# Mixture of experts in a long chain of layers: routed experts computed on tiles of their chosen tokens instead of on all tokens

**Profile.** The page is one execution under the profiler, slowest core; times in us unless marked ns, Lnnn a source line. Parts: engine busy times, 40 slices in busy tenths (PEclk is TensorE's granted clock), DMA queues, the critical chain, the costliest instruction groups (busy, mean ns, idle before and its releaser), DMA issues. The chain is left out here.

```text
span 552.4 us, 9356 instructions
## 1 busy us (share of the span) xinstructions
PE 481.0 (87%) x3151; PEld 336.7 (61%) x3151; DVE 382.8 (69%) x1366; ACT 267.5 (48%) x817; POOL 155.4 (28%) x185
## 2 busy tenths in 40 slices
PE   3920699999988999988888899989999999889977
PEld 2300699898544566776557456757666666567945
DVE  4799978935775566854687678855445556789776
ACT  2798377620524666633246346641222221778643
POOL 4999993030233600001202631111000000020042
PEclk9865569999999999999789999999999999989999
DMA  7104000000373000000011400000000000000001
GB/s 264 63 1 152 1 2 3 1 1 14 141 304 133 1 2 1 2 2 1 0 28 40 118 0 1 2 1 2 1 1 0 1 0 2 0 2 0 2 1 38
DMA packets 8453, 18.37 MB, mean 33 GB/s; under 512 B 1171, under 2 KB 6611, under 8 KB 7894
## 3 DMA queue, kind: packets, MB, share of 16 engines
q1 hardware_dynamic: 8406, 17.78, 9.1%
HBM read 15.99 MB, written 1.79 MB: 32 GB/s over the span
## 5 line engine op out<-in xcount | busy, mean ns | idle before, releaser
L212 POOL TENSOR_SCALAR rtmp<-mv 128x4 f32<-128x4 f32 x18 | 4.4, 245 | 237.4 <-DVE mv L191 206.8
L1879 PEld LDWEIGHTS bank<-arenaA,arenaB 128*128 128x128 f32 x320 | 38.7, 192 | 8.4 <-issue 6.9
L1941 DVE TENSOR_TENSOR arenaB<-xt,bank 128x512 f32<-128x512 f32 x26 | 17.9, 687 | 34.9 <-PE bank L1864 32.1
L1890 ACT ACTIVATE xt<-bank 128x512 f32<-128x512 f32 x26 | 15.5, 598 | 54.3 <-PE bank L1863 53.2
L1863 PE MATMUL bank<-xnT,arenaA 128*128 128x512 f32 x80 | 41.1, 595 | 0.7 <-ACT xnT L270 0.7
L1864 PE MATMUL bank<-xnT,arenaA 128*128 128x512 f32 x80 | 40.9, 592 | 0.0
L263 PE MATMUL bank<-in_ctx 128*128 128x512 f32 (+2 forms) x124 | 40.3, 454 | 0.0
L1879 PE MATMUL bank<-arenaA,arenaB 128*128 128x128 f32 x320 | 38.8, 275 | 0.0
L1100 DVE TENSOR_REDUCE nmax<-bank 128x1 f32<-128x512 f32 x32 | 20.5, 684 | 13.2 <-PE bank L1043 13.2
L263 PEld LDWEIGHTS bank<-in_ctx 128*128 128x128 f32 x124 | 20.0, 196 | 13.4 <-issue 12.8
L1864 PEld LDWEIGHTS bank<-xnT,arenaA 128*128 128x128 f32 x80 | 15.2, 190 | 19.1 <-issue 19.1
(11 more groups left out here) (485 smaller groups left out, 1297.0 us busy)
## 6 DMA issues: line engine op xcount, KB each, us to landing
arenaA<-in_moe_dram SPq DMA_DIRECT2D x1, 3840.0 KB, 11.4
in_dft<-in_dft_dram SPq DMA_DIRECT2D x1, 2048.0 KB, 7.5
in_dft<-in_head_dram SPq DMA_DIRECT2D x1, 2048.0 KB, 7.6
arenaA<-in_l_dram SPq DMA_DIRECT2D x1, 2048.0 KB, 15.9
vw_scratch<-in_dft SPq DMA_DIRECT2D x32, 38.5 KB
arenaB<-vw_scratch SPq DMA_DIRECT2D x2, 576.0 KB, 4.9
in_rows<-in_rows_dram SPq DMA_DIRECT2D x1, 842.5 KB, 6.8
in_ctx<-in_ctx_dram SPq DMA_DIRECT2D x1, 653.0 KB, 5.4
```

What stands on the lines that cost most here:

```text
L1879: ins = nc.tensor.matmul(bank[4 + m % 2][:, q4 * P:(q4 + 1) * P], hid2[:, m % 2, c, q4 * P:(q4 + 1) * P], w[:, 2 * HE + c * P:2 * HE + (c ...
L1890: nc.scalar.activation(sil2[n % 3], bank[n % 2][:], ACT.Silu).then_inc(silu_ready, 1)
L1941: Vv.tensor_tensor(hid2[:, m % 2, c, :], sil2[n % 3], bank[2 + n % 2][:], ALU.mult).then_inc(hid_ready, 1)
```

**Old kernel.**

- median of 3 runs: 552.3 us (551.21 to 554.57)
- span of the profiled execution: 552.4 us
- TensorE (PE) busy: 481.0 us, 87%
- VectorE (DVE) busy: 382.8 us, 69%
- ScalarE (ACT) busy: 267.5 us, 48%
- GpSimd (POOL) busy: 155.4 us, 28%
- first and last start of an expert's up product: 364.5 and 472.2 us
- share of the chain that ended last: L1863, L1864, L1879: 6%, 6%, 6%

**Computes.**

```python
def _L2_ffn_ref(x, router_w, expert_bias, w1, w3, w2, sw1, sw3, sw2):
    E, NSH, TOPK = (8, 2, 2)
    def _ffn(x, w1, w2, w3):                       # 128 -> 256 -> 128
        return jax.nn.silu(x @ w1.T) * (x @ w3.T) @ w2.T
    xf = x.reshape(-1, d)                          # 1024 x 128
    for i in range(sw1.shape[0]):
        shared = shared + _ffn(xf, sw1[i], sw2[i], sw3[i])
    logits = xf @ router_w.T + expert_bias
    rw, sel = jax.lax.top_k(logits, TOPK)
    rw = jax.nn.softmax(rw, axis=-1)
    combine = jnp.einsum('tk,tke->te', rw, jax.nn.one_hot(sel, E))
    def body(acc, ew):
        e1, e3, e2, cw = ew
        return (acc + cw[:, None] * _ffn(xf, e1, e2, e3), None)
    out, _ = jax.lax.scan(body, jnp.zeros_like(xf), (w1, w3, w2, combine.T))
    return (out + shared).reshape(bs, sl, -1)
x = x + _L2_xattn_ref(ctx_768, _layernorm(x), ...)
x = x + _L2_ffn_ref(_layernorm(x), ...)
x = x + _L3_xattn_ref(_layernorm(x), ctx_768, ...)
```

**Modification.** Only the two shared experts are still computed for all tokens, in four steps. For the routed ones, each batch has 15 tiles of 128 rows. TensorE ranks the choices with products against a triangular matrix, VectorE makes a slot of each choice and an expert of each tile, GpSimd scatters the rows of the normalised tokens to a buffer in DRAM (8 indirect DMAs a batch), SyncE loads the buffer in four pieces a batch. TensorE turns each tile, multiplies it by the weights of its expert, whose place it takes from a register, turns the hidden tile and multiplies again; the results are stored to DRAM, and GpSimd gathers them by token (8 indirect DMAs a batch). VectorE weighs and adds them. The norm of batch 0 and the first scores of the last attention now follow the tiles, and the norm of batch 1 stands in the middle of the last attention. The router of batch 0 moves into the end of the attention before. The scratch in DRAM is filled once near the start. The diff, cut to its core:

```diff
+TILES = (2 * S + NE * (P - 1)) // P
+TILE_GROUPS = [(4 * g, min(4 * g + 4, TILES)) for g in range(-(-TILES // 4))]
...
+            sp.wait_ge(bias_rows, 48)
+            for b in range(NB):
+                sp.dma_start(A[f"xs_scratch{b}"].rearrange("(p j) d -> p (j d)", p=P), A["moe"][:, 0:TILES * D]).then_inc(bias_rows, 16)
...
+                if n == NT + 1:
+                    vec_route_scores(dve, st, 0)
+                if n == NT + 2:
+                    vec_route_places(dve, st, 0)
...
-        LATER = tuple(range(NE)) + (NE + 1,)
-        STEPS2 = [(NE, 0), (NE, 1)] + [(e, 0) for e in LATER] + [(e, 1) for e in LATER]
-        FIRST_DONE = 1 + len(LATER)
-        TURN_AT, AHEAD3 = 30, {32: (0, 0), 33: (0, 1), 34: (0, 2), 35: (1, 2), 36: (1, 0), 37: (1, 1)}
-        TURN8 = (0, 7)
...
+        SHARED = [(NE, 0), (NE + 1, 0), (NE, 1), (NE + 1, 1)]
+        NSTEP = 2 * len(SHARED)
+        AHEAD3 = [(0, 0), (0, 1), (0, 2), (1, 2), (1, 0), (1, 1)]
+        TURN8 = (1, 7)
+        LG_AT = (2, 7)
...
+        def pe_rank(pe, b):
+
+            pe.wait_ge(*past(oh_ready, b + 1))
+            o = bank[6 + b][:, 0:OHW]
+            nc.tensor.matmul(o, V["before"], oh[:, b, OH:OH + OHW], start=True, stop=False)
+            for d in range(1, 9):
+                ins = nc.tensor.matmul(o, V["avg"], oh[:, b, OH - NE * d:OH - NE * d + OHW], start=False, stop=(d == 8))
+            ins.then_inc(rank_mm[0], 1)
+
+        def pe_turn_tiles(pe, g):
+
+            pe.wait_ge(*past(xs_in[g % 4], 16 * (g // 4 + 1)))
+            if g == 1:
+                pe.wait_ge(*past(slot_ready, NB))
+            if g >= 2:
+                pe.wait_ge(*past(xsT_ready, g - 1))
+            i0, i1 = GROUPS2[g]
+            for i in range(i0, i1):
+                ins = nc.tensor.transpose(bank[6 + g % 2][:, (i - i0) * P:(i - i0 + 1) * P], xs[:, i, :], ident)
+            ins.then_inc(xs_turned[0], 1)
...
         def pe_moe(pe):
-            for n in range(4 * NX + 2):
-                if n == 0:
-                    pe.wait_ge(ln_T, NB * 6 + 1)
-                    pe.wait_ge(*loaded["moe"])
-                if n == 2:
+            off = []
+            for n in range(NSTEP + 2):
+                if n == 1:
+                    pe_rank(pe, 0)
+                if n == 3:
                     pe_turn(pe, ln_done, NT * 8, xn, [1], TURN8)
-                    pe.wait_ge(ln_T, NB * 6 + 2)
                 if n == 4:
-                    for t in range(NT):
-                        ins = nc.tensor.matmul(bank[7][:, t * NE:(t + 1) * NE], xnT[:, t * P:(t + 1) * P], V["router"], start=True, stop=True)
-                    ins.then_inc(lg_mm, 1)
-                if n < 4 * NX:
-                    (e, b), c = STEPS2[n // 2], n % 2
+                    pe_logits(pe, 1)
+                if n == 7:
+                    pe_rank(pe, 1)
+                if n < NSTEP:
+                    (e, b), c = SHARED[n // 2], n % 2
...
+                if n == NSTEP:
+                    off.extend(pe_offsets(pe, 0))
+                    off.extend(pe_offsets(pe, 1))
+                if n == NSTEP + 1:
+                    pe_turn_tiles(pe, 0)
...
+        def pe_offsets(pe, b):
+
+            pe.wait_ge(*past(woff_ready, b + 1))
+            return nc.values_load_multi_w_load_instructions(woff[0:1, b, 0:TILES], engines=(mybir.EngineType.PE,),
+                                                            min_val=0, max_val=(NE - 1) * WE)[1]
+
+        def pe_tiles(pe, off):
+
+            for i in range(NT2 + 2):
+                if i < NT2:
+                    g = OF2[i]
+                    i0 = GROUPS2[g][0]
+                    if i == i0:
+                        pe.wait_ge(*past(xsT_ready, g + 1))
+                    if i < 2:
+                        pe.wait_ge(hid_ready, NSTEP)
+                    else:
+                        pe.wait_ge(*past(tile_hid, i - 1))
+                    nc.tensor.matmul(bank[i % 2][:], xsT[:, g % 2, (i - i0) * P:(i - i0 + 1) * P], V["moe"][:, bass.ds(off[i], 2 * HE)],
+                                     start=True, stop=True).then_inc(tile_up[0], 1)
+                    if i == i0 + 1 and g + 1 < NG2:
+                        pe_turn_tiles(pe, g + 1)
+                t = i - 2
+                if t >= 0:
+                    g = OF2[t]
+                    t0 = GROUPS2[g][0]
+                    pe.wait_ge(*past(tile_hT, t + 1))
+                    if t == t0:
+                        if g < 2:
+                            pe.wait_ge(moe_added, len(SHARED) - 1 + g)
+                        else:
+                            pe.wait_ge(*past(ys_ready, g - 1))
+                    for c in range(2):
+                        ins = nc.tensor.matmul(bank[4 + g % 2][:, (t - t0) * P:(t - t0 + 1) * P], hTs[:, t % 2, c * P:(c + 1) * P],
+                                               V["moe"][:, 2 * HE + c * P:NE * WE][:, bass.ds(off[t], P)], start=(c == 0), stop=(c == 1))
+                    ins.then_inc(tile_down[0], 1)
+                t = i - 1
+                if 0 <= t < NT2:
+                    pe.wait_ge(*past(tile_hid, t + 1))
+                    for c in range(2):
+                        ins = nc.tensor.transpose(bank[2 + t % 2][:, c * P:(c + 1) * P], hids[:, t % 2, c * P:(c + 1) * P], ident)
+                    ins.then_inc(tile_turned[0], 1)
+            pe_turn(pe, ln_done, NT * 9, xn, [0], TURN3)
+            for s, (t, i) in enumerate(AHEAD3):
+                pe_scores3_ahead(pe, s, t, i)
...
+        def act_ys(act, g):
+
+            act.wait_ge(*past(tile_down, GROUPS2[g][1]))
+            if g >= len(TILE_GROUPS):
+                act.wait_ge(*past(ys_stored, 16 * len(TILE_GROUPS)))
+            w = (GROUPS2[g][1] - GROUPS2[g][0]) * P
+            nc.scalar.copy(ys[:, g % 4, 0:w], bank[4 + g % 2][:, 0:w]).then_inc(ys_ready[0], 1)
+
+        def act_tiles(act):
+
+            act_xsT(act, 0)
+            for i in range(NT2 + 2):
+                if i < NT2:
+                    act.wait_ge(*past(tile_up, i + 1))
+                    if i >= 3:
+                        act.wait_ge(*past(tile_hid, i - 2))
+                    nc.scalar.activation(sils[:, i % 3, :], bank[i % 2][:, 0:HE], ACT.Silu).then_inc(tile_silu[0], 1)
+                    if i - 1 in FIRST2 and OF2[i] + 1 < NG2:
+                        act_xsT(act, OF2[i] + 1)
+                if i - 2 in LAST2:
+                    act_ys(act, LAST2[i - 2])
+            act_turned(act, 7, which=[0], banks=TURN3)
...
+        def pool_scatter(pool, b):
+
+            pool.wait_ge(*past(slot_ready, b + 1))
+            pool.wait_ge(bias_rows, 48 + 16 * NB)
+            for k in range(2):
+                for q4 in range(TB):
+                    g = k * TB + q4
+                    nc.gpsimd.indirect_dma_start(out=A[f"xs_scratch{b}"], out_offset=bass.IndirectOffsetOnAxis(ap=slot[:, b, g:g + 1], axis=0),
+                                                 in_=xn[:, b * TB + q4, :], in_offset=None).then_inc(scattered[b], 16)
+
+        def pool_gather(pool, b):
+
+            pool.wait_ge(*past(ys_stored, 16 * (b + 1) * len(TILE_GROUPS)))
+            if b:
+                pool.wait_ge(*past(x_routed, 1))
+            for k in range(2):
+                for q4 in range(TB):
+                    g = k * TB + q4
+                    nc.gpsimd.indirect_dma_start(out=back[b][:, g, :], out_offset=None, in_=A[f"ys_scratch{b}"],
+                                                 in_offset=bass.IndirectOffsetOnAxis(ap=slot[:, b, g:g + 1], axis=0)
+                                                 ).then_inc(back_second if k else back_first, 16)
+
+        def sync_tiles(sp):
+
+            sp.wait_ge(pv2_mm, NT)
+            for b in range(NB):
+                sp.wait_ge(scattered[b], 16 * 2 * TB)
+                if b:
+                    for g in range(len(TILE_GROUPS)):
+                        sp.wait_ge(*past(xs_in[g], 16))
+                for g, (i0, i1) in enumerate(TILE_GROUPS):
+                    sp.dma_start(xs[:, b * TILES + i0:b * TILES + i1, :], A[f"xs_scratch{b}"][i0 * P:i1 * P, :].rearrange("(j p) d -> p j d", p=P)
+                                 ).then_inc(xs_in[g][0], 16)
+            for g, (i0, i1) in enumerate(GROUPS2):
+                b = g // len(TILE_GROUPS)
+                sp.wait_ge(*past(ys_ready, g + 1))
+                if g == len(TILE_GROUPS):
+                    sp.wait_ge(*past(ys_stored, 16 * g))
+                sp.dma_start(A[f"ys_scratch{b}"][(i0 - b * TILES) * P:(i1 - b * TILES) * P, :].rearrange("(j p) d -> p j d", p=P),
...
+                             ys[:, g % 4, 0:(i1 - i0) * P].rearrange("p (j d) -> p j d", d=D)).then_inc(ys_stored[0], 16)
...
+        def vec_route_slots(dve, st, b):
 
             Vv = nc.vector
-            dve.wait_ge(lg_exp, 1)
-            st.link(Vv.tensor_scalar(wb[:], e2x[:], 1.0, None, ALU.add))
-            st.link(Vv.reciprocal(wa[:], wb[:]))
```

(154 more changed lines are left out.)

213 lines of the change are left out of this document (123 added, 90 removed).

**After the run.** About level: a run takes 0.44% less time than it did.

The changed kernel takes 550.6 us (549.2 to 552.9, 11 runs) against 552.6 us for the kernel before on the same chip. The ratio is 0.9956, 95% interval 0.9934 to 0.9977: 0.4% faster, about 2 us, where 15 us were forecast. The time itself stands just inside the forecast range of 522 to 551 us; an outcome within 1% had been given a chance of 0.09. The profiled execution spans 548.8 us (552.4 before).

What follows compares the result with a forecast made beforehand. TensorE was taken to bound the kernel: 97 us of steps removed, 60 us of tiles added, 37 us left, less 22 us given back, 15 us gained: 537 us, 8 times in 10 between 522 and 551.

Steps and rivals of the forecast that it cites:

- The saving: Routed expert steps replaced by tiles: sixteen steps of 6.0 us removed, 97 us; thirty tiles added, 60 us; 37 us left.
- The entry: Before the tiles: ranking and thirty register loads on TensorE, about 3 us given back.
- The exit: Behind the tiles: norm of batch 0 and six early score pieces no longer woven into expert steps; TensorE waits some 10 us.
- The middle: Middle of the last attention: batch 1 returns, gather hidden, but moments, power, norm and turn exposed, 7 us.
- The feared way to no gain: Both ends of the tiles: sixteen scatters and gathers, 2.5 us of GpSimd each, outlast their cover; run ends near 558 us.
- The clock term: TensorE after the gaps at entry, exit and middle: a lower clock, 2 us given back.

**Why the prediction was wrong.**

**The main cause.** Tiles save TensorE 30.7 us (16 steps of 5.22 us against 52.8 us for thirty tiles), and TensorE then works or stands for 29 us where it did neither before. The costliest place is the entry: thirty weight offsets, one register load each, all ahead of the first tile. With the expert of each tile fixed in the program, so that no register is loaded and the choice made on chip is left out, the gap of 9.3 us shrank to 1.4 us and the time fell by 2.0%, some 11 us by the timed ratios. With these loads and both exposed norms taken away, the norms made without the routed rows, the kernel took 531.5 us, 0.9605 of the kernel before, 22 us less. So the saving is real and was nearly all given back.

The sum by the trace is 30.7 us saved, less 4.0 of ranking, 9.3 of gap and 1.9 of low clock behind it at the entry to the tiles, 7.5 at the exit from them and 6.3 in the middle of the next attention: 1.7 us. Measured were 2 us by the medians and 3.6 us between the two profiled executions.

**The saving was mis-sized.** The prediction had 6.0 us a step, from three busy sums that overlap. The starts in the trace give 5.22 us. It had 97 us removed and 60 us added; it was 83.5 and 52.8. Both terms were too large, the difference, 37 against 30.7, by 6 us.

**The entry was mis-sized, the step that failed worst.** "About 3 us" for ranking and thirty register loads turned out as 4.0 us of ranking products (twice 2.0 us) and 9.3 us of gap: 13.3 us. No row had a price for a register load. Of the gap, 1.4 us stayed with no load at all, a wait for the offsets. Moving half of the loads into the tiles showed 0.40 us for one in the block ahead of them, and 0.11 us for one between products. The Trainium skill, on its page "Runtime: NRT & Kernel Launch", section "Instruction fetch mechanics", puts a register load from HBM at about 200 ns; these come from on-chip memory and cost twice that here, so by this case the measured number is the one to use.

**The exit was right in place and 2.5 us too large.** 10 us of waiting were forecast for the norm of batch 0 and the early scores behind the tiles. From the last tile product to the first turn of probabilities the changed kernel takes 14.8 us, where the kernel before had 7.3 us for the same work (turn 0.44, six pieces 4.1, rest 2.7): 7.5 us. Only 3 us of it are more waiting. The turn took 1.24 us, and the six pieces from 457.75 to 465.74 us, 8.0 us, at a granted clock of 0.65; VectorE's reductions and shifts of the same pieces run beside them from 459.7 to 466.5 us, and no run separates the two. Taking that norm during the tiles gave back 1.5% by the timed ratios, 4.2 us in the trace.

**The middle was right in size, and only partly in cause.** Batch 1 comes back in the middle of the last attention, for which 7 us were forecast. The stretch of TensorE with its norm, from the first turn of probabilities to the first scores of batch 1, grew from 13.1 to 19.4 us, by 6.3; TensorE waits 4.26 us in it for that norm. The stretch also holds one group of turned probabilities and one of their products more than before, 3.3 us, which the next stretch holds less; the two together took 45.1 us before and 51.5 us after. With that norm made early, without the routed rows, the first stretch gave back 3.8 us, and 1.9 us of that went again in the next one, 1.1 us of it behind the additions of returned rows, which have to stand somewhere. Net 0.5%. That 7 came so near to 6.3 is in part luck.

**The feared way to no gain was wrong.** The forecast named indirect transfers of 2.5 us of GpSimd each, a price that no row showed, that outlast their cover. An indirect transfer does not hold GpSimd for 2.5 us. One takes 0.96 us, and the next starts 0.30 us later: 1.26 us for 128 rows of 512 bytes. From issue to landing a scatter takes 2.2 us and a gather 2.5 us (medians). The last scatter of batch 0 began at 378.8 us, the load of its rows at 381.5 us; the products on those rows began at 398.1 us, and in the kernel with the experts fixed, where they began at 390.8 us, the last thing waited for was still not the load; the eight gathers of batch 1 ended at 467.8 us and their rows were used at 481.8 us. Nothing in the bottleneck waited for one. The Trainium skill's page "DMA: Bandwidth & Descriptors", section "Anatomy of one DMA — SWDGE (gpsimd) path", has a fixed 2.0 us and bytes over 436 GB/s, an estimate of 2.15 us for these 64 KB; the trace agrees with 2.2 us for a scatter and is 0.35 us above it for a gather.

**The clock term, 2 us, was used up by the entry alone.** The granted clock was 0.60 in the 8 us without a product and 0.52 in the 4 us after, and 1.00 in the tiles, from 402 to 455 us; sixteen down products took 3.31 us there and 1.95 us in the kernel with the experts fixed, which has no such gap. It fell again behind the last tiles, where TensorE had waited 0.60, 1.75 and 0.74 us, to 0.65 from 457 to 466 us, and behind the 4.26 us wait for the norm of batch 1, to 0.57 from 487 to 495 us, where six score records took 4.47 us against 2.34 us in the kernel before. The kernel before had one such stretch in this part, 484 to 488 us, at 0.57. So the mechanism of this term was right, and its size was that of one of three places. The Trainium skill's page "TensorE: Matmul & The Clock Gate", section "What's actually happening", has 1.2 GHz as the level of an idle engine and 2.4 GHz as that of a busy one, and the trace agrees.

**What to carry to other kernels.**

Price a product by the distance of starts in the timeline, not by busy sums of several lines. When a change makes an engine's addresses depend on data, count the register loads as work of that engine's own queue and put each one between products that are already queued, shortly before its use; a block of thirty ahead of the first tile was paid nearly in full here, 9.3 us of stop and 1.9 us of low clock behind it. When a reordering moves work behind a global step (scatter, gather, norm), list what had been woven into the old loop and now lies open: here taking it away gave as much as taking away the register loads, 1.5% and 0.5% against 2.0%.

**What the runs showed of the hardware that was not expected.**

A register load of TensorE from on-chip memory costs 0.40 us in a block ahead of the tiles and about 0.11 us between products. A register address in a product costs little: the tiles' starts are 46.8 us apart with it and 46.0 us without. Eight gathers of 128 rows each, 1.26 us apart, run between 434 and 444 us beside a TensorE that is busy for 20.00 of the 20 us.
